# Mixture of experts after attention: the gate product in plain fp32, its rows copied once

## The edit

The gate's weights and rows are no longer split. ScalarE copies each transposed half once to XTL, plain fp32, in the place of XT_hi; the product takes `gate_raw` and XTL, one fp32 matmul for each half. VectorE's subtraction and its splitting of the gate's weights go. The waits of TensorE's transposes for a free bank go from VectorE's subtraction (s_xtl) to ScalarE's copy (s_xth). The loops of TensorE and VectorE over the groups are unrolled, and VectorE's order in them is written anew: it waits for the transposes of group G-2, normalises group G, and takes out the logits of group G-2. Later counts of semaphores are adapted.

```diff
-        gate_hi = sb("gate_hi", [P, KC, NX], f32r)
-        gate_lo = sb("gate_lo", [P, KC, NX], f32r)
...
+            with nc.sbuf_tensor("XTL", [P, 2, KC, GT * P], f32) as XTL:
+                pass
             XT_hi = early("XT2_hi", [P, 2, KC, GT * P], f32r)
             XT_lo = early("XT2_lo", [P, 2, KC, GT * P], f32r)
...
-        N_XN, N_T, N_XTL = NT, KC * NG, KC * NG + 2 * KC
+        N_XN, N_T, N_XTL = NT, KC * NG, KC
...
-            act.wait_ge(s_gate, 32)
-            act.activation(gate_hi[:, :, :], gate_raw[:, :, :], ACT.Copy).then_inc(s_whi, 1)
-
-            def logits_hi(G, v):
+
+            def logits_rows(G, v):
                 for c in range(KC):
                     act.wait_ge(s_T, G * KC + c + 1)
-                    act.activation(XT_hi[:, v, c, :], TL_ps[v][c][:, :], ACT.Copy).then_inc(s_xth, 1)
+                    act.activation(XTL[:, v, c, :], TL_ps[v][c][:, :], ACT.Copy).then_inc(s_xth, 1)
 
             def logits_copy(G, v):
                 act.wait_ge(s_lps, G + 1)
                 act.activation(lgT[0:NX, v, :], L_ps[v][0:NX, :], ACT.Copy).then_inc(s_lc, 1)
 
-            logits_hi(0, 0)
-            logits_hi(1, 1)
+            logits_rows(0, 0)
+            logits_rows(1, 1)
             logits_copy(0, 0)
             with act.Fori(0, NG // 2 - 1) as k:
                 for v in range(2):
-                    logits_hi(k * 2 + v + 2, v)
+                    logits_rows(k * 2 + v + 2, v)
                     logits_copy(k * 2 + v + 1, 1 - v)
             logits_copy(NG - 1, 1)
...
-            def logits_lo(G, v):
-                for c in range(KC):
-                    dve.wait_ge(s_xth, G * KC + c + 1)
-                    dve.tensor_tensor(XT_lo[:, v, c, :], TL_ps[v][c][:, :], XT_hi[:, v, c, :].bitcast(f32),
-                                      ALU.subtract).then_inc(s_xtl, 1)
-
             def logits_out(G, v):
                 dve.wait_ge(s_lt, G + 1)
                 dve.tensor_copy(logit[:, bass.ds(G * GT, GT), :],
                                 LT_ps[v][:, 0:GT * NX].rearrange("p (t e) -> p t e", t=GT)).then_inc(s_lg, 1)
 
             logits_xn(0, 0)
-            dve.wait_ge(s_whi, 1)
-            dve.tensor_tensor(gate_lo[:, :, :], gate_raw[:, :, :], gate_hi[:, :, :].bitcast(f32), ALU.subtract)\
-               .then_inc(s_wlo, 1)
             logits_xn(1, 1)
-            logits_lo(0, 0)
-            logits_xn(2, 0)
-            logits_lo(1, 1)
-            with dve.Fori(0, NG // 2 - 2) as k:
-                for v in range(2):
-                    logits_xn(k * 2 + v + 3, 1 - v)
-                    logits_lo(k * 2 + v + 2, v)
-                    logits_out(k * 2 + v, v)
-            logits_xn(NG - 1, 1)
-            logits_lo(NG - 2, 0)
-            logits_out(NG - 4, 0)
-            logits_lo(NG - 1, 1)
-            logits_out(NG - 3, 1)
+            for G in range(2, NG):
+                dve.wait_ge(s_T, (G - 1) * KC)
+                logits_xn(G, G % 2)
+                logits_out(G - 2, G % 2)
...
             def logits_transpose(G, v):
                 pe.wait_ge(s_xn, G * GT + GT)
                 for c in range(KC):
-                    pe.wait_ge(s_xtl, G * KC + c + 1)
+                    if G >= 2:
+                        pe.wait_ge(s_xth, (G - 2) * KC + c + 1)
                     for j in range(GT):
                         mm = pe.transpose(TL_ps[v][c][:, j * P:(j + 1) * P], XN[:, v, j, c * P:(c + 1) * P],
                                           ident[:, :])
                     mm.then_inc(s_T, 1)
 
             def logits(G, v):
-                pe.wait_ge(s_xtl, G * KC + 3 * KC)
-                if not (isinstance(G, int) and G == 0):
+                pe.wait_ge(s_xth, G * KC + KC)
+                if G > 0:
                     pe.wait_ge(s_lc, G)
                     pe.wait_ge(s_lg, G)
                 for c in range(KC):
-                    mm = three(L_ps[v][0:NX, :], gate_hi[:, c, :], gate_lo[:, c, :], XT_hi[:, v, c, :],
-                               XT_lo[:, v, c, :], c == 0, c == KC - 1)
+                    mm = pe.matmul(L_ps[v][0:NX, :], gate_raw[:, c, :], XTL[:, v, c, :], start=(c == 0),
+                                   stop=(c == KC - 1))
                 mm.then_inc(s_lps, 1)
 
             def turn_logits(v):
@@ -1227,15 +1209,14 @@
                                       ident[0:NX, 0:NX])
                 mm.then_inc(s_lt, 1)
 
+            pe.wait_ge(s_gate, 32)
             logits_transpose(0, 0)
-            pe.wait_ge(s_wlo, 1)
             logits_transpose(1, 1)
             logits(0, 0)
-            with pe.Fori(0, NG // 2 - 1) as k:
-                for v in range(2):
-                    logits_transpose(k * 2 + v + 2, v)
-                    logits(k * 2 + v + 1, 1 - v)
-                    turn_logits(v)
+            for G in range(NG - 2):
+                logits_transpose(G + 2, G % 2)
+                logits(G + 1, 1 - G % 2)
+                turn_logits(G % 2)
...
```

More of the change, by code:

```diff
@@ L951, in _ @@
         def _(dve):
-            dve.sem_inc(s_xtl, 2 * KC)
+            dve.sem_inc(s_xtl, KC)
             dve.sem_inc(s_lg, 2)
@@ L1016, in _ @@
                 logits_out(G, G % 2)
-            dve.wait_ge(s_whi, 3)
+            dve.wait_ge(s_T, N_T)
+            dve.wait_ge(s_whi, 2)
             for raw, hi, lo in ((sw13_raw, sw13_hi, sw13_lo), (sw2_raw, sw2_hi, sw2_lo)):
@@ L1246, in group_transpose @@
                 pe.wait_ge(s_xn, N_XN + GT * G + GT)
+                if G == 0:
+                    pe.wait_ge(s_xth, KC * NG)
                 for c in range(KC):
@@ L1293, in _ @@
             group_transpose(0)
-            pe.wait_ge(s_wlo, 3)
+            pe.wait_ge(s_wlo, 2)
             products(0)
```

## What the kernel has to compute

```python
x = x + attention(layernorm(x), ...)
xt = layernorm(x).reshape(-1, 256)               # 4096 tokens
scores = softmax(xt @ gate_w.T, axis=-1)         # gate_w: (8, 256)
_, idx = top_k(scores + gate_bias, 2)
weights = take_along_axis(scores, idx, axis=1)
for e in range(8):
    gate_e = sum(where(idx == e, weights, 0.0), axis=1)
    h = silu(xt @ w1[e].T) * (xt @ w3[e].T)
    y = y + gate_e[:, None] * (h @ w2[e].T)
z = silu(xt @ sw1.T) * (xt @ sw3.T) @ sw2.T
out = x + y + z
```

## Where the time went without the edit

| | before |
|---|---|
| median of 3 runs | 702.37 us (701.21 to 706.25) |
| profiled execution, time / span | 706.59 us / 704.9 us |
| mean granted TensorE clock | 0.896 |
| PE busy | 597.2 us (85%) |
| DVE (VectorE) busy | 438.4 us (62%) |
| ACT (ScalarE) busy | 340.4 us (48%) |
| transposes of the gate stage (L1209) on the chain that ended last | 1% of the span |

### Its profile

One profiled execution on the slowest core, in us unless ns is written; L12 is line 12 of the kernel. 1 busy time (PEld: TensorE's weight loads), 2 busy tenths in 40 slices (PEclk: granted clock), 3 DMA queues, 4 the chain that ended last, 5 costly groups with the idle time before them and its releaser, 6 DMA issues.

```text
span 704.9 us, 11323 instructions
## 1 busy us (share of the span) xinstructions
PE 597.2 (85%) x3548; PEld 514.7 (73%) x3548; DVE 438.4 (62%) x1144; ACT 340.4 (48%) x710; POOL 187.9 (27%) x373
## 2 busy tenths in 40 slices
PE   3969999978798994960886784999999999989995
PEld 1847799966678993540665673888888888878884
DVE  6654897884489757877484664444444444447775
ACT  0416978332597842532344442455555555543331
POOL 2002110010122001003666673255555555420000
PEclk9888589999757997985788997999999999999998
DMA  9994000000000006500212222233333333249112
GB/s 296 327 180 1 1 1 1 2 1 1 0 1 1 2 1 220 228 0 30 91 68 82 77 98 82 70 105 106 106 102 103 106 106 106 84 167 375 66 63 84
DMA packets 56843, 62.46 MB, mean 89 GB/s; under 512 B 14579, under 2 KB 50164, under 8 KB 56788
## 3 DMA queue, kind: packets, MB, share of 16 engines
q1 hardware_dynamic: 49216, 43.46, 21.5%
q0 software_dynamic: 6480, 17.77, 7.0%
q10 hardware_dynamic: 1092, 0.53, 0.3%
HBM read 30.37 MB, written 31.37 MB: 88 GB/s over the span
## 4 chain that ended last, share of the span: by engine, by line
PE 42%; DVE 8%; issue 4%; ACT 4%; another core or an unknown queue 3%; POOL 0%; DVEq 0%; ACTq 0%; POOLq 0%
PE bank L1200 12%; PE bank L1202 12%; PE bank L1201 12%; PE bank L1321 2%; PE bank L1337 2%; PE bank L1209 1%; DVE hf L1130 1%; ACT W_hi L903 1%; ACT h_hi L883 1%; DVE XT_lo L1011 1%; DVE XR L966 1%; DVE X L1121 1%; DVE XN L966 1%; PE bank L1250 1%
## 5 line engine op out<-in xcount | busy, mean ns | idle before, releaser
L835 POOL DMA_INDIRECT token_out<-YS,to_row x71 | 69.7, 982 | 99.2 <-ACT YS L933 95.6
L819 POOL DMA_INDIRECT slots_in<-XR,slot x64 | 66.8, 1044 | 90.8 <-DVE XR L1100 73.0
L570 PE MATMUL a_bank<-VO,E_hi 128*128 128x258 f32 x272 | 79.3, 292 | 3.6 <-DVE E_lo L477 3.6
L574 PE MATMUL a_bank<-VO,E_lo 128*128 128x258 f32 x272 | 78.9, 290 | 0.0
L572 PE MATMUL a_bank<-VO,E_hi 128*128 128x256 f32 x272 | 78.8, 290 | 0.0
L1200 PE MATMUL bank<-XT_hi,sw_hi 128*128 128x512 f32 x128 | 54.0, 422 | 18.0 <-DVE XT_lo L1011 16.4
L1171 DVE TENSOR_TENSOR hr<-bank,sr 128x256 f32<-128x256 f32 x71 | 30.2, 425 | 61.9 <-issue 48.8
L1200 PE MATMUL bank<-sw_hi,h_hi 128*128 128x256 f32 x128 | 39.2, 306 | 31.0 <-DVE h_lo L1141 27.2
L1200 PE MATMUL bank<-W_hi,XST_hi 128*128 x142 | 62.3, 438 | 0.5 <-DVE XST_lo L1175 0.5
L449 DVE TENSOR_SCALAR E<-a_bank 128x512 f32<-128x512 f32 (+3 forms) x80 | 44.4, 604 | 25.6 <-PE a_bank L560 25.4
L921 ACT ACTIVATE sr<-bank 128x256 f32<-128x256 f32 x71 | 27.4, 385 | 64.1 <-PE bank L1202 63.2
(11 more groups left out here) (233 smaller groups left out, 1687.4 us busy)
## 6 DMA issues: line engine op xcount, KB each, us to landing
XS<-slots_in SPq DMA_DIRECT2D x71, 129.0 KB
YG<-token_out SPq DMA_DIRECT2D x16, 512.0 KB, 7.8
slots_in<-blank SPq DMA_DIRECT2D x7, 1161.0 KB, 14.0
W_raw<-in_wT_dram SPq DMA_DIRECT2D x8, 768.0 KB, 12.3
X<-in_x_dram SPq DMA_DIRECT2D x8, 512.0 KB, 6.6
out_dram<-X SPq DMA_DIRECT2D x32, 128.0 KB, 1.8
token_out<-YS,to_row POOLq DMA_INDIRECT x71, 2.4
slots_in<-blank SPq DMA_DIRECT2D x1, 1032.0 KB, 13.5
```

The lines of the kernel that those rows point to most:

```text
L570: pe.matmul(O_ps[Q % 2][j][:, 0:D + 2], E_hi[:, n % NE, cols], VO[:, kt, 0:D + 2], start=(kt == 0), stop=False)
L574: mm = pe.matmul(O_ps[Q % 2][j][:, 0:D + 2], E_lo[:, n % NE, cols], VO[:, kt, 0:D + 2], start=False, stop=(kt == qt))
L819: pool.indirect_dma_start(out=xs, out_offset=bass.IndirectOffsetOnAxis(ap=slot[k][:, t:t + 1], axis=0), in_=XR[:, t % 4, k, :], in_offset= ...
L835: pool.indirect_dma_start(out=ys, out_offset=bass.IndirectOffsetOnAxis(ap=to_row[:, i:i + 1], axis=0), in_=YS[:, i % NYS, :], in_offset=No ...
```

## A guess before measuring

The prediction took TensorE to set the pace in the gate stage, with all losses reaching the end: 702.4 us plus 3.6 for fp32 products plus 9.6 for five pauses, about 716 us, range 710 to 728.

## Timing with the edit

The edit cost 2.1% of the run time.

Over 10 runs of each kernel on the same chips the changed kernel takes 721.43 us (715.61 to 727.37), the one before 706.27 us (701.08 to 716.38). The ratio is 1.0206, with a 95% interval of 1.0160 to 1.0252: by it the change makes the kernel about 14.5 us slower, and by the medians 15.2 us. Some executions fall in a slower state of the chip; ratios here leave them out, while medians and ranges are of all.

A forecast was written before the change was run, and what follows sets the result against it.

The forecast's parts named there:

- TensorE sets the pace of the stage: Gate stage: TensorE's chain of 2.75 us a group has no waits; added time should all reach the kernel's end.
- An fp32 product of 512 columns takes about 0.87 us at full clock: Gate products: two fp32 products take 1.74 us a group against 1.39 for six, adding 3.6 us over the stage.
- the surcharge of the first group at the low clock: First gate group: fp32 products at the low clock add some 1.2 us, part of the 3.6 us.
- Copy and normalising stand between turn and transposes: Gate groups 3 to 7: VectorE's new order makes TensorE wait 1.9 us five times, 9.6 us.
- The pauses may bring the clock down: Gate stage: pauses may lower the clock to 0.50, adding 10 to 15 us.
- the far side: Slower outcome: clock down to 0.50 in the gate stage, or attention's 0.46 us records at full speed; either adds 10 to 15 us.
- The sum: Whole kernel: 702.4 + 3.6 + 9.6, about 716 us, range 710 to 728.
- The strongest way to end not slower: Gate stage: normalising hides behind longer products, fp32 costs little more than one pass, saving up to 0.9 us a group; 697 us.

## Afterwards

### Why the prediction was right, and which of its terms were off

The main cause of the loss is VectorE's new order in the gate stage. It normalises a group only after it has taken out logits that TensorE turns directly before it needs that group. TensorE then pauses ahead of its transposes five times, 1.57 us each, 7.8 us in all, and in three later groups the granted clock is down to between 0.52 and 0.62 while TensorE works, which costs 5.0 us more. The measured ratio to the kernel before is 1.0206 (1.0160 to 1.0252). With the old products and the new order alone it is 1.0188 (1.0142 to 1.0235); with the fp32 products and the old order 0.9988 (0.9922 to 1.0054).

- *TensorE sets the pace of the stage, and all that it loses there reaches the end.* Right. The stage grew from 24.3 to 39.6 us, and what follows it stayed at 403.7 and 402.7 us. VectorE's saved subtractions, 8.8 us of its busy time, gave nothing back.
- *An fp32 product of 512 columns takes about 0.87 us at full clock, so the products add 3.6 us.* Right in kind and nearly in size, in part by luck, since two errors cancel. Two of them take 1.81 us, 0.91 us each, so a group costs 0.43 us more and not 0.35; the surcharge of the first group at the low clock was put at 1.2 us and was 0.7 us with the old order. With the old order on VectorE and only the fp32 products and unrolled loops left of the change, the stage grew by 3.7 us (28.0 against 24.3 us). The estimate rested on attention's fp32 product having run at half speed, because its 1.8 ns a column equal those of the fp32 transposes at a clock of 0.50; the profile shows 1.00 for that stretch. Half of 1.8 ns, over two records of 512 columns, is 0.92 us, so the 0.87 us was a slip of the sum. The gate's fp32 products bear the halving out: 1.81 us for 4 records of 512 columns at 1.00 is 0.88 ns a column, and 3.51 us at 0.52 is 1.71 ns. "FP8 and Floating Point Precision" in the Trainium skill says, under "TensorE Precision Notes", that true fp32 takes 4 passes through the array; this trace agrees, as one pass of 512 columns took 0.23 us in the split products and one fp32 product 0.91 us.
- *Copy and normalising stand between turn and transposes five times, 1.9 us each, 9.6 us.* The mechanism was right, the term too large: 1.57 us, 7.8 us in all. The 1.9 us were read from the kernel before, with its rolled loop on VectorE. The kernel before with the new order alone had four pauses of 1.96 to 1.98 us in its rolled loop and one of 1.66 us behind it, so the size fitted the rolled form of the code; in the unrolled one VectorE starts the copy 0.02 us after the turn and the normalising right behind it.
- *The pauses may bring the clock down, which adds 10 to 15 us.* This was put on the far side and left out of the likeliest case, and that step failed: the clock fell in all three profiled executions with unfilled pauses, at a smaller price. In the changed kernel it cost 5.0 us: the transposes of two groups took 1.70 and 1.35 us instead of 1.09, and the products of three 2.84, 3.20 and 3.51 us instead of 1.81. In the split kernel with the new order, the products of three groups took about 2.5 us instead of 1.4, and the clock cost about 4.6 us. In both profiled executions of the changed kernel the clock fell in the same group, the sixth. With ten unread transposes in each pause, order and products as changed, it stayed at 1.00 from the third group's transposes on, in two profiled executions, and from there on the stage was 5.0 us shorter (29.6 against 34.6 us). With the fp32 products and the old order, without pauses, it stayed at 1.00 too. So the pauses bring it down, not the fp32 products. "TensorE: Matmul & The Clock Gate" in the Trainium skill, section "A second HAM failure mode: psum-queue depth-cycling", tells of a kernel whose TensorE idles briefly and often between groups of matmuls, so that the clock swings between its two levels, at the cost of throughput. The traces with pauses agree (stretches at 0.52 to 0.62 between stretches at 1.00), and those without pauses show no swing.
- *The sum.* Forecast was 716 us, 13.2 us over 702.4; measured is 721.4 us, in the range of 710 to 728, and 14.5 us over the kernel before by the ratio. Read from the rows, the 15.3 us by which the stage grew in the profiled executions are 7.8 us of pauses, 5.0 us of low clock, 3.0 us of products at full clock and 0.4 us of transposes that take 1.09 us behind a pause and not 1.02, less 0.9 us at the start of the stage, where the clock happened to rise sooner. (From the first transposes to the end of the first products it took 5.07 and 5.09 us in the changed kernel and 6.43 to 6.69 us in three executions of the other kernels with fp32 products.) That 13.2 lies so near is therefore luck in part: a pause priced 1.8 us too high and a surcharge of 1.2 us at the start that turned out as a gain stood in for most of the clock's 5.0 us. The rest of the distance from 716 to 721.4 us is the kernel before, whose median over 10 runs is 3.9 us above that of its first three.
- *The strongest way to end not slower, hidden normalising and cheap products, 697 us.* Neither happened. (By its own 0.9 us a group, seven groups would have given 696 us.) With the normalising hidden again by the old order the kernel took about as long as before (0.9988), not less: an fp32 product takes 0.91 us, as long as four passes of 0.23 us, and replaces three.

What stays open: with the pauses filled the whole kernel took 712.3 us, 1.0060 (1.0023 to 1.0097) of the kernel before, a gain on the changed one of about 10 us where the clock in the gate stage explains 5. In both profiled executions with filled pauses the stretch from the gate stage to the first experts was 6 to 8 us shorter than in the changed kernel, most of it (5.6 and 5.1 against 10.3 and 11.0 us) between the last scatter of tokens and the experts' first tokens. The split kernel with the new order had that short way too (6.1 us), without filling, and the times of the filled kernel on the second chip scatter too much (711 to 728 us) to say whether the gain belongs to the filling. Nor is it shown how the 3.7 us divide between fp32 products and unrolling.

### What to carry to other kernels

Where one engine works ahead for another through two buffers, look at what its instruction order waits for: a result placed in front of the next piece of work, and produced just before that piece is wanted, puts the whole preparation on the chain, however idle the engine is. Here that order alone was worth about 13 us (1.0188 of the kernel before), while the arithmetic that the change was about lengthened its stage by less than 4. When pauses appear on TensorE, also price the granted clock in the stretches behind them, since work that never waits can be slower for it: here 5.0 us on top of 7.8 us of pauses.

### What was not expected of the hardware

- The clock fell after three pauses of 1.57 us with 3.2 us of uninterrupted work between them; with split products it fell after two pauses of about 1.97 us. The low stretches (3.50 to 4.55 us in the changed kernel) are longer than the pauses, and a group's fp32 products went from 1.81 us to as much as 3.51 us in them.
- At full clock an unread transpose of 128 columns costs 0.13 us (ten in 1.31 us), and filling a pause with ten of them did not delay the work behind: at full clock a group took 4.82 us with them and without.
- The granted clock in the profile read 1.00 for attention's first fp32 products, which took 1.8 ns a column; in the gate stage a column took 0.88 ns at 1.00 and 1.71 ns at 0.52. The likelier reading is that the first row of the clock is wrong and these products ran at the low level; no run shows it directly.
